# Two token halves at the start, and the reciprocal deviation on ScalarE, in a fused state-space and expert layer

### What is the reference?

```python
xz = einsum('bld,ed->ble', x, W_in);  x_inner, z = split(xz, 2)
x_conv = silu(conv1d_depthwise(x_inner, conv_w, width 3, padding 1) + conv_b)
dt = softplus(x_conv @ dt_w.T + dt_b);  A_exp = exp(A * dt)
y = cumsum(x_conv * dt * A_exp, axis=1) * A_exp + x_conv * Dp
y = (y * silu(z)) @ W_out.T
x = layernorm(x + y)                       # (v - mean) / sqrt(var + 1e-5)
scores = softmax(x @ gate_w.T);  the two best of 8 experts are kept
ffn = sum_e c_e * ((silu(x@w1_e + b1_e) * (x@w3_e + b3_e)) @ w2_e + b2_e) + shared expert
x = layernorm(x + ffn)
```

### What does the change do?

- The first transfer is cut at column FIRST: weights and the first 256 tokens go first, the other tokens in a second transfer with a semaphore of their own. The first projection is two products of 256 tokens, and the four `keep_warm` products behind it go.
- The halo columns of the projection move from the psum bank of unit AO's step projection to that of unit C's. The products `steps_from_c` no longer wait for the last tap; the product into C's bank does.
- The reciprocal deviation of both norms is exp(-0.5 * ln(var + eps)) on ScalarE in place of an addition on VectorE and a power on GpSimd. The table loaded before the decays now holds both functions; the same table is loaded once more at ScalarE's end.
- GpSimd splits the first group of w2 and the second of w13 after the products `decay_z`, not before them. At the last norm VectorE does the statistics half by half.

```diff
+    FIRST = X_F + HALF + 2
-        ps_halo = psDO[:, 0:4]
+        ps_halo = psDC[:, 0:4]
@ sync
-            sp.dma_start(lead[:, 0:LEAD_1], lead_1).then_inc(lead_loaded[0], 16)
+            sp.dma_start(lead[:, 0:FIRST], lead_1[:, 0:FIRST]).then_inc(lead_loaded[0], 16)
+            sp.dma_start(lead[:, FIRST:LEAD_1], lead_1[:, FIRST:]).then_inc(front_rest_loaded, 16)
@ tensor
                 pe.wait_ge(lead_loaded[0], 16)
-                project(psA[:, 0:T], win_a, x_front).then_inc(projected, 1)
-                keep_warm(psC, 4)
+                project(psA[:, 0:HALF], win_a, x_front[:, 0:HALF])
+                pe.wait_ge(front_rest_loaded, 16)
+                project(psA[:, HALF:T], win_a, x_front[:, HALF:]).then_inc(projected, 1)
                 pe.wait_ge(lead_loaded[1], 16)
...
                 pe.wait_ge(silu_done, 2)
+                steps_from_c()
                 pe.wait_ge(convolved, 10)
-                steps_from_c()
                 step_from(psDC, DT_CC, C, start=True)
@ scalar
+            def x1_inv_std(i):
+                at = slice(2 * i, 2 * i + 2)
+                act.wait_ge(x1_mean_ready, i + 1)
+                act.activation(log_var[:, at], mv[:, at, 1], ACT.Ln, bias=eps[:, 0:1]).then_inc(x1_log_ready, 1)
+                act.wait_ge(x1_log_ready, i + 1)
+                act.activation(rstd[:, at], log_var[:, at], ACT.Exp, scale=-0.5).then_inc(x1_rstd_ready, 1)
...
-            act.preload_act_table_set("exp_and_others")
+            act.preload_act_table_set("natural_log_exp_and_others")
             decay(C)
...
             split_b2()
+            x1_inv_std(0)
+            x1_inv_std(1)
             copy_x1(0)
...
             split_h(7)
+            act.preload_act_table_set("natural_log_exp_and_others")
+            sum_inv_std(0)
+            sum_inv_std(1)
@ vector
-                at = slice(2 * i, 2 * i + 2)
-                dve.wait_ge(x1_mean_ready, i + 1)
-                dve.tensor_scalar(ve[:, at], mv[:, at, 1], EPS, None, ALU.add).then_inc(x1_var_ready, 1)
...
-            for c in range(3):
-                sum_stats(c)
-            sum_mean_var(0)
-            sum_stats(3)
-            sum_var(0)
-            sum_mean_var(1)
-            sum_var(1)
+            for i in range(2):
+                for c in (2 * i, 2 * i + 1):
+                    sum_stats(c)
+                sum_mean_var(i)
@ gpsimd
             build_constants()
-            split_first()
-            low_w13(1)
+            split_w13_first()
             pool.wait_ge(gaps_cleared, 1)
             decay_z(1)
             decay_z(0)
+            low_w13(1)
+            split_w2_first()
+            low_w13(2)
             low_w2(1)
-            x1_inv_std(0)
-            x1_inv_std(1)
-            low_w13(2)
             low_b2()
             low_w2(2)
             for k in range(NX):
                 if k not in VECTOR_LOWS:
                     low_h(k)
-            sum_inv_std(0)
-            sum_inv_std(1)
```

More of the change, by code:

```diff
@@ L103, in build @@
         y = sb("y", [P, 2, T])
-        minus_half = sb("minus_half", [P, NCH])
-        ve, ve2 = sb("ve", [P, NCH]), sb("ve2", [P, NCH])
+        eps = sb("eps", [P, 1])
+        log_var, log_var2 = sb("log_var", [P, NCH]), sb("log_var2", [P, NCH])
         r = sb("r", [P, NCH, P])
@@ L148, in build @@
         lead_loaded = [sem("lead_loaded0"), sem("lead_loaded1")]
+        front_rest_loaded = sem("front_rest_loaded")
         wz_loaded, wdt_loaded, wout_loaded = (sem(n + "_loaded") for n in ("wz", "wdt", "wout"))
@@ L170, in build @@
             "x1_sums_done", "x1_mean_ready", "x1_rstd_ready"))
-        x1_var_ready, fin_var_ready = sem("x1_var_ready"), sem("fin_var_ready")
+        x1_log_ready, fin_log_ready = sem("x1_log_ready"), sem("fin_log_ready")
         x1_ready, x1_turned, x1_high, x1_copied, x1_low = (sem(n) for n in (
@@ L502, in copy_x1, with sum_inv_std @@
                     act.activation(x1h[:, at], ps_turn[i], ACT.Copy).then_inc(x1_high, 1)
+            def x1_inv_std(i):
[4 more added lines that the diff above has]
+                act.activation(rstd[:, at], log_var[:, at], ACT.Exp, scale=-0.5).then_inc(x1_rstd_ready, 1)
+            def sum_inv_std(i):
+                at = slice(2 * i, 2 * i + 2)
+                act.wait_ge(fin_mean_ready, i + 1)
+                act.activation(log_var2[:, at], mv2[:, at, 1], ACT.Ln, bias=eps[:, 0:1]).then_inc(fin_log_ready, 1)
+                act.wait_ge(fin_log_ready, i + 1)
+                act.activation(rstd2[:, at], log_var2[:, at], ACT.Exp, scale=-0.5).then_inc(fin_rstd_ready, 1)
             def exp_scores():
@@ L776, in sum_mean_var @@
                 last.then_inc(fin_mean_ready, 1)
[L778 to L781, removed]
             def norm_sum(i):
@@ L864, in build_constants @@
                 pool.memset(comb[:], 0.0)
-                pool.memset(minus_half[:], -0.5)
+                pool.memset(eps[:], EPS)
                 pool.memset(group_keep[:], 1.0).then_inc(cleared, 1)
@@ L885, in decay_z, with split_w13_first, split_w2_first @@
                 pool.tensor_tensor(decayed_z[:, t], ae[:, u], sz[:, t], ALU.mult).then_inc(decayed_z_ready, 1)
[L887 to L895, removed]
+            def split_w13_first():
+                pool.wait_ge(w13_loaded[0], 16)
+                pool.tensor_copy(group(w13_h, 0), group(w13_raw, 0)).then_inc(first_high, 1)
+                pool.wait_ge(first_high, 1)
+                pool.tensor_tensor(group(w13_l, 0), group(w13_raw, 0), group(w13_h, 0).bitcast(F32),
+                                   ALU.subtract).then_inc(w13_low, 1)
+            def split_w2_first():
+                pool.wait_ge(w2_loaded, 16)
+                pool.tensor_copy(group(w2_h, 0), group(w2_raw, 0)).then_inc(first_high, 1)
+                pool.wait_ge(first_high, 2)
+                pool.tensor_tensor(group(w2_l, 0), group(w2_raw, 0), group(w2_h, 0).bitcast(F32),
+                                   ALU.subtract).then_inc(w2_low, 1)
             def low_w13(g):
```

### What does the profiler show before the change?

One profiled execution on the slowest core, in us unless ns is written; L12 is line 12 of the kernel. 1 busy time (PEld: TensorE's weight loads), 2 busy tenths in 40 slices (PEclk: granted clock), 3 DMA queues, 4 the chain that ended last, 5 costly groups with the idle time before them and its releaser, 6 DMA issues.

```text
span 59.8 us, 936 instructions; the slowest of 8 cores (58.6 to 59.8 us)
## 1 busy us (share of the span) xinstructions
PE 52.1 (87%) x320; PEld 42.4 (71%) x320; DVE 42.1 (70%) x104; ACT 30.3 (51%) x47; POOL 26.9 (45%) x36
## 2 busy tenths in 40 slices
PE   2999999969999999989989999999999999983000
PEld 2995674334569999979969877887889989961000
DVE  4004098998469599997875888866899699758730
ACT  5300529979979994000071697837892877100000
POOL 6895000899591598004599000002946548000800
PEclk9999999999999999999999999999999999999985
DMA  0799999960000000000000000000000000000032
GB/s 0 212 300 158 266 234 297 265 244 21 0 11 0 0 0 0 0 0 5 0 0 0 0 0 0 0 11 0 0 0 0 0 0 0 0 0 0 0 102 73
DMA packets 1987, 3.29 MB, mean 55 GB/s; under 512 B 192, under 2 KB 1216, under 8 KB 1984
## 3 DMA queue, kind: packets, MB, share of 16 engines
q1 hardware_dynamic: 1984, 3.25, 19.7%
HBM read 2.99 MB, written 0.26 MB: 54 GB/s over the span
## 4 chain that ended last, share of the span: by engine, by line
PE 41%; DVE 9%; POOL 2%; issue 1%; DVEq 1%
PE psD L226 5%; PE psD L224 5%; PE psD L225 4%; PE psC L226 2%; PE psC L224 2%; PE psZA L299 2%; PE psC L225 2%; DVE o_tm L786 2%; PE psA L348 2%; PE psZC L226 2%; PE psZC L225 2%; PE psZC L224 2%; PE psZA L348 2%; DVE stats L770 1%; POOL rstd L921 1%; DVE y L656 1%
## 5 line engine op out<-in xcount | busy, mean ns | idle before, releaser
L231 PEld LDWEIGHTS psC<-idle 128*128 128x128 f32 x60 | 7.3, 197 | 1.0 <-issue 1.0
L231 PE MATMUL psC<-idle 128*128 128x128 f32 x60 | 7.3, 278 | 0.0
L231 PE MATMUL psD<-idle 128*128 128x128 f32 x32 | 5.7, 353 | 1.1 <-DVE idle L576 1.1
L915 POOL TENSOR_TENSOR h_l<-conv,h_h 128x512 fp32r<-128x512 f32 x2 | 2.6, 1301 | 8.6 <-ACT h_h L523 8.6
L231 PEld LDWEIGHTS psD<-idle 128*128 128x128 f32 x32 | 5.4, 261 | 1.1 <-DVE idle L576 1.1
L516 ACT ACTIVATE s_act<-psD,lead 128x512 f32<-128x512 f32 x8 | 5.4, 686 | 1.1 <-PE psD L226 0.5
L892 POOL CAST w_h<-w_raw 128x768 fp32r<-128x768 f32 (+1 forms) x2 | 1.8, 895 | 5.3 <-DMA w_raw<-w_dram 5.3
L614 DVE TENSOR_TENSOR psD<-dt,xconv 128x512 f32<-128x512 f32 x3 | 3.0, 1036 | 1.5 <-ACT dt L477 1.5
L583 DVE SCALAR_TENSOR_TENSOR conv<-psA,lead,conv 128x511 f32<-128x511 f32 (+1 forms) x4 | 3.0, 748 | 1.5 <-ACT conv L462 1.5
L899 POOL TENSOR_TENSOR w_l<-w_raw,w_h 128x768 fp32r<-128x768 f32 x2 | 3.6, 1814 | 0.7 <-ACT w_h L485 0.7
L499 ACT ACTIVATE x1h<-psC 128x256 fp32r<-128x256 f32 x1 | 0.4, 385 | 7.0 <-PE psC L325 7.0
(11 more groups left out here) (200 smaller groups left out, 158.5 us busy)
## 6 DMA issues: line engine op xcount, KB each, us to landing
w_raw<-w_dram SPq DMA_DIRECT2D x3, 384.0 KB, 9.7
w_raw<-w_dram SPq DMA_DIRECT2D x1, 576.0 KB, 9.1
lead<-lead_dram SPq DMA_DIRECT2D x1, 352.0 KB, 3.1
lead<-lead_dram SPq DMA_DIRECT2D x1, 288.5 KB, 3.5
out_dram<-o_tm SPq DMA_DIRECT2D x2, 128.0 KB, 2.2
wdt_sb<-w_dt_dram SPq DMA_DIRECT2D x1, 224.0 KB, 5.4
wout_gate<-w_out_gate_dram SPq DMA_DIRECT2D x1, 132.0 KB, 5.9
wz_sb<-w_z_dram SPq DMA_DIRECT2D x1, 128.0 KB, 4.3
```

The lines of the kernel that those rows point to most:

```text
L231: pe.matmul(dst[:, 0:P], idle[:], idle[:], start=True, stop=True)
L915: pool.tensor_tensor(h_l[:, k], h[k], h_h[:, k].bitcast(F32), ALU.subtract).then_inc(hidden_low[k], 1)
```

### How long did it take before?

| | |
|---|---|
| median of 3 runs | 61.53 us |
| profiled execution: its time | 61.68 us |
| profiled execution: span of the slowest core | 59.8 us |
| TensorE busy (matmul) | 52.1 us, 87% |
| VectorE busy | 42.1 us, 70% |
| ScalarE busy | 30.3 us, 51% |
| GpSimd busy | 26.9 us, 45% |
| mean granted TensorE clock, slowest core | 0.983 |

### What was expected?

TensorE works through the experts without pause from about 31 to 53 us; the change acts on the chains of short steps before and after. Start and steps 0.55, norms 0.3 and 0.6: 1.45 us, so 60.1 us, range 59.4 to 60.8.

### What happened to the run time?

The kernel now needs 2.4% less time.

The kernel after takes 60.19 us (median) against 61.64 us for the kernel before in the same comparison: ratio 0.9761, 95% interval 0.9722 to 0.9800. In a second comparison it took 60.23 against 61.64 us, ratio 0.9771 (0.9735 to 0.9806). The forecast was 60.1 us.

The account below looks back on a forecast made before the run.

Parts of the forecast that it names:

- Split transfer: Start: the first projection follows directly on the warm-up products, so half its input landing earlier starts nothing earlier; no gain counted.
- should be there in time: Start: the second half of the first transfer, issued about half a microsecond later, should still land in time.
- Dropped zero products: Start: dropping 1.19 us of filler brings the next projection forward, but VectorE is busy with first-tile taps; 0.2 us counted.
- Step products: Before the third softplus: the 1.14 us product need not wait for the last tap, so the softplus loses its 0.36 us wait.
- ScalarE's own order allows no more: Softplus steps: TensorE finishes over a microsecond sooner, but ScalarE's order limits the gain to the third softplus's 0.36 us wait.
- First norm: First norm, power and epsilon addition replaced: gains about 0.3 us, where VectorE's scaling of the first half becomes the limit.
- Last norm: Norm at the kernel's end: gains about 0.6 us, one power and one addition shorter; two ScalarE activations about 0.23 us each.
- The added table load and GpSimd's moved splits: The load falls into ScalarE's idle end and the moved splits have slack; no cost counted.
- The way to slower: Fewer zero products drop TensorE's clock before the step products; their 4.5 us double, time near 63.5 us; chance of slower 0.05.

### Why was the prediction right in its sum, and where its steps missed?

The kernel became 1.45 us faster (61.64 to 60.19 us), as forecast (60.1 us). The main cause is two waits of the chain made shorter, by the medians about equally. With only the halo columns moved and the products from unit C (the last 64 channels) ahead of the last tap's wait, the kernel took 61.06 instead of 61.65 us; with only the two norms' deviation on ScalarE it took 61.06 us as well. Together that is 1.18 of the 1.45 us. The rest, 0.2 to 0.3 us, goes with the zero products (`keep_warm`) that were dropped behind the first projection, net of what the split transfer costs: put back, the kernel took 60.42 us (ratio 0.9796, 0.9766 to 0.9825; the interval overlaps with that of the kernel after, so this share is read from medians and traces).

The stages below are read on core 3, the core shown before and after.

**Split transfer: nothing forecast, and it cost.** The forecast counted nothing for it, because the first projection starts behind the warm-up products anyway. That held: it starts at 4.63 us in both kernels and ends near 6.55. The step that failed is "should be there in time": it looked at the second half of the first transfer alone. The transfer behind it, for unit C, is issued 0.48 us later too (1.65 instead of 1.17 us), and once issued it took longer to land (4.3 to 5.9 us over the cores of two executions, 3.5 to 5.0 us with the first transfer whole; why is not shown). TensorE waited for it, on seven of eight cores in one execution and on all eight in another, 0.24 to 2.00 us. With the transfer whole and all else as after, the kernel took 59.94 us, so the split gives back about a quarter of a microsecond; the timed intervals (0.9689 to 0.9745 against 0.9722 to 0.9800) just overlap, and the traces carry the rest: unit C's projection begins at 6.48 us on its latest core, against 7.58. On cores whose first projection took the same 1.91 to 1.92 us, the wait of 1.03 us put the first norm's last mean 0.4 us later (28.36 us, against 27.96 with the transfer whole), while waits of 0.31 and 0.61 us put it no later.

**Dropped zero products: 0.2 forecast, 0.31 on core 3.** The limit was named rightly: VectorE is busy with the first tile's taps and gained only the gap ahead of the second (0.61 us earlier on TensorE became 0.31 us at the softplus). The bracket of 0.21 us understated that gap: from the halo tap to the second tile's first tap it was 0.42 us (8.99 to 9.41) and became 0.13 (8.98 to 9.11).

**Step products: 0.36 forecast, 0.58 measured (0.57 with the halo columns and the order of the products changed alone).** The forecast was that TensorE's step products need no longer wait for the last tap, and that the third softplus thereby loses its wait. The mechanism held; the term was too small, at "ScalarE's own order allows no more". The forecast took the idle time in front of the third softplus. But ScalarE's instructions overlap when nothing holds them: a softplus of 0.69 us is followed by the next after 0.57 us (two took 1.26 us). A bracket of 0.36 us thus hides 0.11 us more, and the second softplus had also waited about 0.1 us, with no bracket at all: with the old order of the products (only the norms changed) those that it reads ended at 16.49 us, and it began at 16.54. The Trainium skill (ScalarE: Activation LUTs, What ACT_TABLE_LOAD costs) states that back-to-back activations overlap by about 93 ns; the trace shows somewhat more, 0.69 + 0.69 - 1.26 = 0.12 us.

**First norm: 0.3 forecast, 0.14 arrived.** VectorE's scaling came sooner, as forecast: the second half was scaled 0.42 us earlier after its mean. What failed is the assumption that this scaling would be the limit, with TensorE free. Eight zero products stood in its program ahead of the transposes and ran to 28.91 us, and the transposes started behind them at 28.75, later than the rows were ready (28.56). In the kernel before they also began 1.79 us behind the start of these products (27.84 and 29.63), but the second half's scaling (29.84) came later still. With six zero products instead of eight, the first expert product came 0.20 us nearer to the mean and VectorE's scaling was the limit; the kernel's time moved too little to tell (ratios 0.9754 and 0.9771).

**Last norm: 0.6 forecast, 0.51 measured,** from the first addition to the last scaling (4.23 to 3.72 us). The two activations took 0.29 and 0.20 us instead of 0.23 each; the four scalings, in a row as before, took 1.39 us (1.38 before).

**The added table load and GpSimd's moved splits cost nothing that the trace shows,** as forecast. The load (50.04 to 51.32 us) is over before the first mean. GpSimd has all splits of weights done by 29.2 us. One product on VectorE, which had taken 1.72 us while GpSimd split w13, took about 0.7 in the new order, but VectorE then waits 1.39 us for the decay, so that this is off the chain. The moved splits were not run by themselves.

**The way to slower did not decide the median, but it exists.** The forecast's strongest rival was TensorE at its lower clock behind the missing zero products, with the step products doubled and the time near 63.5 us. That price was not worked out: 4.5 us on top of 60.1 would be 64.6. In one execution of the kernel after, TensorE on one core waited 2.00 us for the transfer of unit C and then worked at a granted clock of 0.50; it was unit C's and the next projections that doubled, not the step products, and this execution took 63.18 us.

That the sum met the measured gain is luck: the errors cancelled. On core 3 start and step products gave 0.33 us more than forecast, and the two norms together 0.25 us less.

### What carries over to other kernels?

Read an engine's wait from the distance between the starts of its instructions, not from the idle time alone: here overlapping instructions hid about a tenth of a microsecond per gap. After a chain has been shortened, count the filler work behind it again, because what fitted the old wait holds up the new one. And before a transfer is split, see what the first piece would release: here the consumer was busy anyway, and the transfer behind it was issued half a microsecond later and landed later still.

### What did the runs show of the hardware?

The first projection, the same two passes, took 1.04 us on one core of the kernel before and 1.92 us on another; the granted clock stands at 1.00 in both stretches. The 16 warm-up passes ahead of it took 3.78 us, 0.24 us each, under the same record of 1.00, where 46 such passes later took 5.30 us, 0.12 us each. The record and the products' own times thus differ at the start by a factor of two, and the profile leaves the cause open. The difference spreads the cores: the first middle tap begins between 5.77 and 6.71 us.

On two cores the clock fell behind a wait. Windows of the kernel after, core 4, the one held up: stretch, busy time of PE, PEld, DVE, ACT and POOL, granted clock, DMA share, GB/s.

```profile
4.30:5.30 1.00, 1.00 (x6) 0.55 (x4) 0.00 (x0) 0.00 (x0) 1.00 (x1) 1.00 0.46 120
5.30:7.30 2.00, 0.01 (x1) 0.00 (x0) 1.66 (x3) 0.78 (x1) 0.04 (x1) 1.00 0.91 252
7.30:9.30 2.00, 2.00 (x12) 1.23 (x12) 0.54 (x1) 0.00 (x0) 0.00 (x0) 0.50 0.93 271
9.30:13.40 4.10, 4.10 (x9) 2.02 (x8) 2.76 (x6) 2.19 (x3) 2.25 (x2) 0.50 0.96 282
```

TensorE stood idle for 2.00 us, waiting for the transfer of unit C; then the granted clock was 0.50 (1.2 GHz), and unit C's projection took 1.97 us instead of 1.08. This core's span was 61.4 us. With six zero products ahead of the transposes the same was seen on one core behind 2.65 us of waiting (span 61.7 us, the execution 63.51 us); two more of the seven executions of that kernel, not profiled, took 63.35 and 63.60 us, each with one core at a mean clock of 0.92. On another core a wait of 1.62 us left the clock at 1.00. The profiles of the kernels with the transfer whole, or with the zero products back, show no such stretch, and none of their twelve executions took over 60.7 us. The wait is for the transfer that the split puts back, so the split may well be the cause; no run here shows that, nor how often it happens. The gain of the change does not rest on this. The Trainium skill (TensorE: Matmul & The Clock Gate, HAM oscillation — how this bites in real kernels) states that a wait for a DMA can send the engine back to its half clock; these rows agree, with waits of 2.00 and 2.65 us ahead of it.
